# Eight of the 800 tiles of table rows fetched row by row by SyncE instead of by GpSimd's indirect DMA

## The diff under test

Eight tiles, the last of pairs 13, 25, 37, ... 97, are no longer gathered by GpSimd. SyncE reads the tile's 128 source nodes from `src_rows`, where they lie as integers, into registers, and issues one DMA of 512 bytes for each row into one of two new buffers (`fetched`). It does that for 11 rows in each pair from 4 to 99, behind the two loads of the pair, so that a tile takes 12 pairs (11 times 11 rows, and 7). ScalarE copies the whole tile into its place in `gathered` in the step of its own number, two steps ahead of its use. The gather ahead of the missing one counts double on its semaphore, so that the waits that follow keep their values.

```diff
+FETCH_ROWS, FETCH_STEPS = 11, 12
+FETCHED = list(range(13, 98, FETCH_STEPS))
...
+        fetched = sb("fetched", [P, 2, C])
...
+            def fetch_rows(n):
+
+                f, at = divmod(n - (FETCHED[0] - FETCH_STEPS + 3), FETCH_STEPS)
+                if not 0 <= f < len(FETCHED) or at * FETCH_ROWS >= P:
+                    return
+                if f == 0 and at == 0:
+                    wait_table(sp)
+                if at == 0 and f > 1:
+                    sp.wait_ge(placed, f - 1)
+                g = FETCHED[f] * PAIR + PAIR - 1
+                parts = range(at * FETCH_ROWS, min((at + 1) * FETCH_ROWS, P))
+                rows = nc.values_load_multi_w_load_instructions(
+                    src_rows[g % P:g % P + 1, g // P, :].rearrange("a (p j) -> a j p", j=TILES)
+                    [:, ORDER[TILES - 1], parts.start:parts.stop], engines=(SP_ENGINE,), min_val=0, max_val=N - 1,
+                    skip_runtime_bounds_check_because="the edge's source node, which the inputs bound")[1]
+                for part, row in zip(parts, rows):
+                    sp.dma_start(fetched[part:part + 1, f % 2, :], table[bass.ds(row, 1), :])\
+                        .then_inc(rows_in[f % 2], 16)
+
             for n in range(BODY, PAIRS):
                 sp.wait_ge(eaT_ps, n - BODY + 1)
                 load_edges(n)
                 sp.wait_ge(tw_ready, n - BODY + 1)
                 load_weights_of(n)
+                if n == BODY:
+                    sp.wait_ge(src_in, 48)
+                fetch_rows(n)
...
                 for q in range(PAIR):
                     for t in range(TILES):
+                        if p in FETCHED and q * TILES + t == PAIR * TILES - 1:
+                            continue
...
                         gather_rows(gathered[:, p % BODY * PAIR + q, t * C:(t + 1) * C], table,
-                                    src_e[:, p * PAIR + q, t:t + 1], landed)
+                                    src_e[:, p * PAIR + q, t:t + 1], landed,
+                                    32 if p in FETCHED and q * TILES + t == PAIR * TILES - 2 else 16)
...
+            def place_rows(p):
+
+                f = FETCHED.index(p)
+                act.wait_ge(rows_in[f % 2], (f // 2 + 1) * (16 * P))
+                act.wait_ge(pre_ready, p - (BODY - 1))
+                nc.scalar.activation(gathered[:, p % BODY * PAIR + PAIR - 1, (TILES - 1) * C:TILES * C],
+                                     fetched[:, f % 2, :], ACT.Copy).then_inc(placed, 1)
...
+                if s in FETCHED:
+                    place_rows(s)
```

More of the change, by code:

```diff
@@ L43 @@
 ACT_ENGINE = mybir.EngineType.Activation
+SP_ENGINE = mybir.EngineType.SP
 P = 128
@@ L205, in gnn_kernel @@
         gather_in = [[sem(f"gather_in{i}_{part}") for part in range(2)] for i in range(BODY)]
+        rows_in = [sem(f"rows_in{i}") for i in range(2)]
+        placed = sem("placed")
         last_gather_in = [sem(f"last_gather_in{i}") for i in range(1 + TILES)]
@@ L485, in _, with gather_rows @@
             pool.memset(zero_c[:, :], 0.0).then_inc(zero_ready, 1)
-            def gather_rows(to, rows, index, landed):
-                pool.indirect_dma_start(to, None, rows, bass.IndirectOffsetOnAxis(index, 0)).then_inc(landed, 16)
+            def gather_rows(to, rows, index, landed, by=16):
+                pool.indirect_dma_start(to, None, rows, bass.IndirectOffsetOnAxis(index, 0)).then_inc(landed, by)
             for g in range(RAW):
```

## The program it belongs to

```python
ef  = relu(edge_attr @ We1 + be1) @ We2 + be2        # edge_attr: 106250 x 64
ef  = ef * sigmoid(edge_weight[:, None] @ Wt + bt)
msg = relu(concatenate([x[src], ef], axis=1) @ Wn1 + bn1) @ Wn2 + bn2
out = segment_sum(msg, dst, num_segments=6250) + x
y   = layernorm(x + out)
```

## The kernel as it stood

| | before |
|---|---|
| median of 3 runs | 1062.9 us (1062.37 to 1063.44) |
| the profiled execution | 1062.99 us, span 1061.2 us |
| PE busy | 859.3 us (81%) |
| POOL busy | 789.2 us (74%) |
| DVE busy | 648.6 us (61%) |
| ACT busy | 587.9 us (55%) |
| granted TensorE clock, mean | 0.945 |

### Profiler output for the unedited kernel

The page is one execution under the profiler, slowest core; times in us unless marked ns, Lnnn a source line. Parts: engine busy times, 40 slices in busy tenths (PEclk is TensorE's granted clock), DMA queues, the critical chain, the costliest instruction groups (busy, mean ns, idle before and its releaser), DMA issues.

```text
span 1061.2 us, 15682 instructions
## 1 busy us (share of the span) xinstructions
PE 859.3 (81%) x5031; PEld 627.9 (59%) x5032; DVE 648.6 (61%) x1688; ACT 587.9 (55%) x649; POOL 789.2 (74%) x841
## 2 busy tenths in 40 slices
PE   6899998688787788797797877877787887887884
PEld 6667666466566466465666555655555664555664
DVE  4767775655746656555466656566466465556566
ACT  5576766546555556455464645556455455655541
POOL 7777777777777777777777777777777777777773
PEclk9999999989999989889898999999999899999897
DMA  8965554444544444444444444444444444444221
GB/s 240 284 215 157 158 164 139 132 143 122 143 141 135 127 145 125 131 151 123 132 142 124 142 142 133 133 142 132 132 130 145 134 135 129 142 123 144 82 53 48
DMA packets 78755, 148.43 MB, mean 140 GB/s; under 512 B 19176, under 2 KB 47015, under 8 KB 78663
## 3 DMA queue, kind: packets, MB, share of 16 engines
q1 hardware_dynamic: 49446, 89.26, 26.1%
q0 software_dynamic: 26624, 54.58, 20.2%
q10 hardware_dynamic: 2592, 3.48, 0.9%
HBM read 140.85 MB, written 6.40 MB: 139 GB/s over the span
## 4 chain that ended last, share of the span: by engine, by line
POOL 55%; issue 24%; DMA 6%; PE 6%; DVE 6%; ACT 1%; DVEq 1%; SPq 1%; ACTq 0%; POOLq 0%
POOL gathered L488 55%; DMA gathered<-node_table,src_e 4%; DVE h L1081 2%; PE psS L761 2%; PE psM L802 1%; DMA x_sb<-in_x 1%; PE psE L827 1%; DMA spans_dram<-span_i 1%; DVE onehot L1087 1%; PE psH L815 1%; ACT tw L604 0%; ACT h L549 0%; DVEq L357 0%; SPq L403 0%; SPq L409 0%
## 5 line engine op out<-in xcount | busy, mean ns | idle before, releaser
L488 POOL DMA_INDIRECT gathered<-node_table,src_e x800 | 757.3, 947 | 245.2 <-issue 239.9
L761 PE MATMUL psS<-onehot,h 128*128 128x128 f32 x1656 | 232.1, 298 | 101.9 <-ACT h L549 99.5
L612 ACT ACTIVATE h<-psH,be_c 128x1024 f32<-128x1024 f32 x104 | 115.8, 1113 | 332.2 <-PE psH L815 332.1
L1081 DVE TENSOR_TENSOR h<-psM,gathered 128x1024 f32<-128x1024 f32 (+1 forms) x104 | 122.7, 1183 | 267.1 <-DMA gathered<-node_table,src_e 234.1
L761 PEld LDWEIGHTS psS<-onehot,h 128*128 128x128 f32 x1656 | 215.1, 209 | 119.8 <-ACT h L549 63.2
L604 ACT ACTIVATE tw<-ew,bt_c,wt_c 128x1024 f32<-128x1024 f32 x104 | 235.4, 2265 | 12.6 <-DVE efw L1102 12.4
L802 PE MATMUL psM<-wn,efw 128*128 128x128 f32 x1664 | 214.8, 286 | 4.8 <-DVE h L1081 4.8
L827 PE MATMUL psE<-h,we 128*128 128x512 f32 x416 | 214.6, 640 | 0.0
L802 PEld LDWEIGHTS psM<-wn,efw 128*128 128x128 f32 x1664 | 206.9, 203 | 5.6 <-DVE h L1081 5.6
L1102 DVE SCALAR_TENSOR_TENSOR efw<-psE,be_c,tw 128x1024 f32<-128x1024 f32 x104 | 133.1, 1280 | 85.2 <-PE psE L827 84.0
L1087 DVE TENSOR_SCALAR onehot<-split_ids,dst_e 128x65 f32<-128x65 f32 x832 | 173.9, 272 | 0.0
(11 more groups left out here) (111 smaller groups left out, 338.0 us busy)
## 6 DMA issues: line engine op xcount, KB each, us to landing
ew<-in_edge_weight SPq DMA_DIRECT2D x104, 512.0 KB, 3.9
ea<-in_edge_attr SPq DMA_DIRECT2D x104, 256.0 KB, 3.1
gathered<-node_table,src_e POOLq DMA_INDIRECT x800, 2.5
x_sb<-in_x SPq DMA_DIRECT2D x6, 512.0 KB, 9.3
out_y<-x_sb ACTq DMA_DIRECT2D x12, 256.0 KB
node_table<-gathered SPq DMA_DIRECT2D x7, 256.0 KB, 5.6
node_table<-h SPq DMA_DIRECT2D x4, 256.0 KB, 3.9
h<-in_x,raw_e POOLq DMA_INDIRECT x16, 6.5
```

What stands on the lines that cost most here:

```text
L488: pool.indirect_dma_start(to, None, rows, bass.IndirectOffsetOnAxis(index, 0)).then_inc(landed, 16)
L612: nc.scalar.activation(h1[:, s % 2, :], psH[:, :, :].rearrange("p r e -> p (r e)"), ACT.Relu, bias=be1_c[:, :]).then_inc(h1_ready, 1)
L761: return nc.tensor.matmul(to, h[:, (k - SUM_LAG) % BODY * PAIR + q, t * C:(t + 1) * C], hot, start=(t == 0), stop=(t == TILES - 1))
L1081: return nc.vector.tensor_tensor(to, of, rows, ALU.add)
```

## Forecast, written ahead of the run

GpSimd's gathers were taken to bound the kernel from pair 4 on: 1062.9 us less 10.0 us for eight gathers is 1052.9 us, plus 0.6 us for landings, predicted as 1053.5 us, between 1051.5 and 1060 us.

## Timing with the edit

The edit hardly moved the run time (-0.45%).

| | before | after |
|---|---|---|
| median | 1063.17 us (1062.37 to 1063.79, 4 runs) | 1057.49 us (1056.46 to 1060.79, 4 runs) |
| ratio | | 0.9955, 95% interval 0.9941 to 0.9969 |
| the profiled execution | 1062.99 us, span 1061.2 | 1060.79 us, span 1059.0 |
| PE / POOL / DVE / ACT busy, us | 859.3 / 789.2 / 648.6 / 587.9 | 865.2 / 782.3 / 649.5 / 590.3 |
| granted clock, mean | 0.945 | 0.932 |

The kernel is faster by 5.7 us between the medians (4.8 us by the ratio), about half of the 10.0 us that eight gathers cost. The profiled execution is the slowest of the four and gained 2.2 us in span, so it shows the loss at its largest; no trace shows the other three.

What follows compares the result with a forecast made beforehand.

Steps and rivals of the forecast that it cites:

- GpSimd sets the pace, and a gather is worth 1.25 us: From pair 4 to the end GpSimd bounds the kernel; eight gathers fewer at 1.25 us each save 10.0 us.
- The additions on SyncE fit into its waits: On SyncE, eleven rows at 0.4 to 0.6 us take 4.4 to 6.6 us, within waits of about 8.8 us a pair.
- The loads are four pairs ahead, so a late SyncE does no harm: On SyncE, the loads of edges are four pairs ahead in any case; no cost was added for them.
- GpSimd's wait for the addition of pair p - 2 stays hidden: On GpSimd, that addition comes about 5 us into the gathers of pair p - 1, so its wait should stay hidden.
- ScalarE's copies and the traffic cost nothing that matters: ScalarE's eight copies, about 0.3 us each, lie off the path in an engine 55% busy; traffic adds 0.6 us.
- The 0.6 us added for landings under more traffic: An allowance of 0.6 us, added to the 1052.9 us sum, for DMA landings under more traffic.
- The way to the other side: At 0.9 us a row, SyncE takes 10.7 us a pair and sets the pace for 96 pairs: about 1125 us; slower 0.16.

## Review

### Why the prediction was right in direction and wrong in size

The forecast was 1053.5 us, a gain of 9.4 us; the change measured 1057.49 us, a gain of 5.7 us between the medians and 4.8 us by the ratio. The time lies in the range given, 1051.5 to 1060 us, but the gain was forecast at up to twice its size.

**The main cause.** The first of the eight fetched tiles was late, and the delay came back to GpSimd at pair 20. SyncE had 85 us, from 45.6 us to 130.6 us, for loads and rows that took it 99.8 us, and its waits between 60 and 130 us fell from 59.8 us to 0.2 us. ScalarE then waited 16.0 us for the tile of pair 13. From pair 20 on GpSimd waits for VectorE's addition of pair p - 2 instead of p - 4, and there it waited 8.0 us. In that profiled execution, the slowest, this closes the sum: 10.0 us of gathers less 7.7 us (8.0 us in place of the usual 0.3 us) are 2.3 us, and the span fell by 2.2 us. Five runs bear it out. With that tile alone fetched the kernel took 1065.7 us against 1062.5 before. With the other seven and not that one it took 1055.3 us. With GpSimd's closer wait beginning at pair 32 instead of 20 it took 1052.8 us, although ScalarE still waited 14.4 us, and the same edit in the kernel before brought nothing (1062.5 us). With SyncE relieved of the register loads and address arithmetic, all 1024 DMAs kept but from rows at fixed places, it took 1053.5 us.

**GpSimd sets the pace, and a gather is worth 1.25 us.** Right. Where its path was kept free, the eight gathers brought 9.7 us and 9.3 us of the 10.0 us worked out, and a gather took 947 ns before and after.

**The additions on SyncE fit into its waits.** This is the step that failed, twice. First, the term was mis-sized: a row was estimated at 0.4 to 0.6 us, and cost 0.64 us, 0.23 us of it for the register, 0.41 us for address and issue, so 7.0 us for eleven where 4.4 to 6.6 us were forecast. Second, and worse, the sum of eleven was set against the mean room of a pair, 862 us of waits over all pairs, or 8.8 us in a pair of 10.0 us. The first tile is fetched in the stage where a pair lasts 7.2 to 7.6 us. Two loads, 0.9 us together, leave 6.3 us of 7.2 us, and the upper end of the estimate, 6.6 us, did not fit into that either. Nor had SyncE slack to start with: it fetched behind the loads for pairs 4, 5 and 6, which the kernel before issues within 3 us, and of the 23.4 us that it was late by pair 15, 18.0 us were there by pair 9. In the later stage it did fit: SyncE kept 170 us of waits and ScalarE waited for no other tile.

**The loads are four pairs ahead, so a late SyncE does no harm.** True of the loads: no engine waited for one, though they came up to 23.4 us later. But the fetched rows have no such lead: the last seven are issued one step before ScalarE copies the tile, so most of the lag, 16.0 us, became a wait of ScalarE.

**GpSimd's wait for the addition of pair p - 2 stays hidden.** Right in the steady stage, where the addition was done some 4 to 7 us before GpSimd began the pair's gathers, and wrong at pair 20, the first with this wait, as the lag was still there: the addition of pair 18 began at 209.38 us, 12.6 us later than before, and GpSimd had finished the gathers of pair 19 at 203.4 us.

**ScalarE's copies and the traffic cost nothing that matters.** Right: a copy took 0.3 us, and with all DMAs and copies in place 9.3 us of 10.0 us remained. The 0.6 us added for landings under more traffic are not shown by themselves; the gains of 9.7 us and 9.3 us leave 0.3 and 0.7 us, which is inside their intervals.

**The way to the other side**, SyncE at over 10 us a pair and 1125 us for the kernel, did not come. Its own terms, 96 pairs longer by 0.7 us than before, give 1130 us. It had the right engine, but it too looked only at the mean pace, and not at the one stage where SyncE was short.

### What to carry to other kernels

Work moved to an idle engine must fit into its room stage by stage: take the engine's waits in each window, above all where the others run faster than the mean because a ring was filled ahead. A producer with a deadline needs slack at its first deadline as well as in the mean; starting with the second tile (pair 25) gave up one gather's gain and removed the stall. A stall is worth what the engine that sets the pace waits for it in the end: here 14 to 16 us on ScalarE were nearly free, or cost 4 to 5 us, by where GpSimd's next tight wait stood.

### What the runs showed of the hardware that was not expected

A stall of one engine lowered TensorE's clock, so that the first work behind it was slow too. The windows of the kernel after (busy us of PE, PEld, DVE, ACT, POOL, then granted clock, DMA share, GB/s):

```profile
100.00:130.00 30.00, 29.22 (x178) 20.61 (x177) 21.81 (x52) 20.60 (x21) 22.69 (x25) 1.00 0.47 151
130.00:147.00 17.00, 4.34 (x37) 3.92 (x35) 5.44 (x13) 0.98 (x3) 13.04 (x14) 0.71 0.48 150
147.00:155.00 8.00, 7.42 (x21) 3.77 (x22) 1.59 (x3) 5.51 (x7) 5.87 (x8) 0.56 0.43 146
```

Behind 12.66 us without a matmul the granted clock was 0.56, near its lower level, 1.2 instead of 2.4 GHz, and the product `psE` took 3.71 us at 149.66 us against 1.91 us in the pairs ahead of the stall. From 155 to 175 us it was 1.00 again. The Trainium skill, "TensorE: Matmul & The Clock Gate", section on what is actually happening, says that the throttled state is the default one and that activity releases it; the trace agrees.

Nor was the clock the same in executions with nearly the same stall. TensorE after the next gaps, here and, second, in the kernel with the first tile alone fetched:

```profile
178.15 0.77 PE L789 MATMUL psS<-wn,staged_own 128*128 128x128 f32 x2 [2.51 <-ACT h L590]
...
179.99 2.61 PE L804 MATMUL psS<-onehot,h 128*128 128x128 f32 x16
```

```profile
175.99 0.46 PE L789 MATMUL psS<-wn,staged_own 128*128 128x128 f32 x2 [2.50 <-ACT h L590]
...
176.95 1.95 PE L804 MATMUL psS<-onehot,h 128*128 128x128 f32 x16
```

Behind nearly the same gap the sixteen products took 2.61 us and 1.95 us; from 175 to 200 us the granted clock was 0.93 and 1.00, from 147 to 155 us 0.56 and 0.79. VectorE's addition of pair 18 came at 209.38 and 205.66 us, and GpSimd waited 8.0 and 5.1 us for it. How much of the spread between the executions, 1056.46 to 1060.79 us, comes from this no run shows.

A fetched row costs SyncE far more than its DMA's own 0.23 us: 0.64 us with its source node loaded into a register, against 3.25 / 11 = 0.30 us with a fixed address.
